# Both channel halves of the mamba convolution as shifted matmuls on TensorE

## The diff under test

The tap-scaled weights are made for all 256 channels instead of 128, and the tap table in SBUF grows from 128 x 4 x 128 to 128 x 4 x 256 floats. Both channel halves are now computed by four shifted matmuls each, so a block's projection has 10 matmuls where it had 7. The multiply-adds on DVE, the two copies on ACT, the buffers `xp`, `conv` and `conv_w`, and the waits between them are gone; ACT's Silu of the second half reads PSUM directly, behind that of the first half.

```diff
--- before.py
+++ after.py
@@ -801,11 +801,10 @@
         self.w_out = sb("w_out", [P, IC, D])
         self.w_b = sb("w_b", [P, IC, DS])
         self.w_c = sb("w_c", [DS, DI])
-        self.conv_w = sb("conv_w", [P, IC, DC])
         self.conv_b = sb("conv_b", [P, IC])
-        self.taps = sb("taps", [P, DC, P])
+        self.taps = sb("taps", [P, DC, DI])
         loads = [(self.w_in, "w_in"), (self.w_out, "w_out"), (self.w_b, "w_b"), (self.w_c, "w_c"),
-                 (self.conv_w, "conv_w"), (self.conv_b, "conv_b"), (self.taps, "conv_taps")]
+                 (self.conv_b, "conv_b"), (self.taps, "conv_taps")]
         self.loaded, self.to_load = net.sem("mb_w_loaded", ctx), 16 * len(loads)
         start_loads(net, loads, self.loaded)
 
...
@@ -921,17 +917,6 @@
                     c["mi_stats"].wait(dve, b + 1)
                     in_ln.chain(dve, c, b, stats[1])
 
-                def convolve(b):
-
-                    c["tap_ready"].wait(dve, b + 1)
-                    for j in range(DC - 1):
-                        ins = dve.scalar_tensor_tensor(out=conv[:, :], in0=xp[:, j:j + S], scalar=conv_w[:, 1, j:j + 1],
-                                                       in1=conv[:, :], op0=ALU.mult, op1=ALU.add)
-                        if j < DC - 2:
-                            c["conv_step"].by(ins)
-                            c["conv_step"].wait(dve, b * (DC - 2) + j + 1)
-                    c["conv_ready"].by(ins)
-
                 def scan(b):
                     c["taken_ready"].wait(dve, b + 1)
                     c["y_ready"].wait(dve, b)
@@ -950,9 +935,9 @@
 
                 dve.wait_ge(held.loaded, held.to_load)
                 for j in range(DC):
-                    last = dve.tensor_tensor(taps[:, j, :], taps[:, j, :], w_in[:, 0:P], ALU.mult)
+                    last = dve.tensor_tensor(taps[:, j, :], taps[:, j, :], w_in[:, 0:DI], ALU.mult)
                 last.then_inc(folded, 1)
-                dve.wait_ge(padded, 6)
+                dve.wait_ge(padded, 5)
                 for s in range(first, B + 1):
                     if there(s - 1):
                         add(s - 1)
@@ -964,8 +949,6 @@
                         add_normed(s + 4)
                     if there(s):
                         gate_y(s)
-                    if there(s + 2):
-                        convolve(s + 2)
                     if s < 0 and there(s + 5):
                         combine_first(s + 5)
 
@@ -976,24 +959,15 @@
                     c["z_ready"].wait(act, b - 1)
                     c["xt_ready"].by(act.activation(xt[b % 2][:, LEAD_IN:], t_ps[:, :], ACT.Copy))
 
-                def silu_c0(b):
+                def silu_c(b):
                     c["z_ready"].wait(act, b + 1)
                     c["u_ready"].wait(act, b - 1)
-                    c["c0_ready"].by(act.activation(xc[b % 2][:, 0, :], z_ps[:, 0, :], ACT.Silu, bias=conv_b[:, 0:1]))
-
-                def copy_xp(b):
-                    c["conv_ready"].wait(act, b)
-                    c["xp_ready"].by(act.activation(xp[:, LEAD_IN:], z_ps[:, 1, :], ACT.Copy))
-                    c["c1_ready"].wait(act, b)
-                    c["tap_ready"].by(act.activation(conv[:, :], z_ps[:, 1, :], ACT.Copy, scale=conv_w[:, 1, DC - 1:DC]))
+                    for ch in range(IC):
+                        c[f"c{ch}_ready"].by(act.activation(xc[b % 2][:, ch, :], z_ps[:, ch, :], ACT.Silu, bias=conv_b[:, ch:ch + 1]))
 
                 def silu_z(b):
                     c["gated_ready"].wait(act, b - 1)
                     c["gate_ready"].by(act.activation(gate[b % 2][:, :, :], z_ps[:, IC:, :], ACT.Silu))
-
-                def silu_c1(b):
-                    c["conv_ready"].wait(act, b + 1)
-                    c["c1_ready"].by(act.activation(xc[b % 2][:, 1, :], conv[:, :], ACT.Silu, bias=conv_b[:, 1:2]))
 
                 def take(b):
                     c["u_ready"].wait(act, b + 1)
...
@@ -1012,8 +984,7 @@
                         c["turned"].wait(act, s + 2)
                         in_ln.normalise(act, c, s + 3, xn[(s + 3) % 2], net.x[:, tiles_of(s + 3), :])
                     if there(s + 2):
-                        silu_c0(s + 2)
-                        copy_xp(s + 2)
+                        silu_c(s + 2)
                         silu_z(s + 2)
                     if there(s + 3):
                         copy_xt(s + 3)
@@ -1032,10 +1003,11 @@
                 def project(b):
                     c["xt_ready"].wait(pe, b + 1)
                     c["gate_ready"].wait(pe, b)
-                    c["tap_ready"].wait(pe, b)
-                    for j in range(DC):
-                        pe.matmul(z_ps[:, 0, :], taps[:, j, :], xt[b % 2][:, j:j + S], start=j == 0, stop=j == DC - 1)
-                    for ch in range(1, 2 * IC):
+                    for ch in range(IC):
+                        for j in range(DC):
+                            pe.matmul(z_ps[:, ch, :], taps[:, j, ch * P:(ch + 1) * P], xt[b % 2][:, j:j + S],
+                                      start=j == 0, stop=j == DC - 1)
+                    for ch in range(IC, 2 * IC):
                         last = pe.matmul(z_ps[:, ch, :], w_in[:, ch * P:(ch + 1) * P], xt[b % 2][:, LEAD_IN:],
                                          start=True, stop=True)
                     c["z_ready"].by(last)
...
@@ -1934,8 +1906,7 @@
     a["w_out"] = i["L0_attn_w_out"].reshape(IC, P, D).transpose(1, 0, 2)
     a["w_b"] = i["L0_attn_w_B"].reshape(IC, P, DS).transpose(1, 0, 2)
     a["w_c"] = i["L0_attn_w_C"]
-    a["conv_w"] = i["L0_attn_conv_w"].reshape(IC, P, DC).transpose(1, 0, 2)
-    a["conv_taps"] = rows(np.ascontiguousarray(i["L0_attn_conv_w"][:P, 0, :].T))
+    a["conv_taps"] = rows(np.ascontiguousarray(i["L0_attn_conv_w"][:, 0, :].T))
     a["conv_b"] = i["L0_attn_conv_b"].reshape(IC, P).T
     w = i["L1_attn_w_attn"]
     q, k, v = np.split(w[:, :2048], [1024, 1536], 1)
```

More of the change, by code:

```diff
@@ L824, in combine_mamba @@
         xt = [sb(f"xt{u}", [P, LEAD_IN + S]) for u in range(2)]
-        xp = sb("xp", [P, LEAD_IN + S])
-        conv = sb("conv", [P, S])
         xc = [sb(f"xc{u}", [P, IC, S]) for u in range(2)]
@@ L839, in combine_mamba @@
         padded, folded = net.sem("mb_padded", ctx), net.sem("mb_folded", ctx)
-        names = ("first_added used scaled x_ready turned xt_ready z_ready xp_ready tap_ready conv_step conv_ready c0_ready c1_ready "
+        names = ("first_added used scaled x_ready turned xt_ready z_ready c0_ready c1_ready "
                  "gate_ready u_ready taken_ready state_ready y_ready gated_ready o_ready added")
@@ L846, in combine_mamba @@
         w_in, w_out, w_b, w_c, taps = held.w_in, held.w_out, held.w_b, held.w_c, held.taps
-        conv_w, conv_b = held.conv_w, held.conv_b
+        conv_b = held.conv_b
         first = -5
@@ L876, in _ @@
                     pool.memset(xt[u][:, 0:LEAD_IN], 0.0).then_inc(padded, 1)
-                pool.memset(xp[:, 0:LEAD_IN], 0.0).then_inc(padded, 1)
                 pool.memset(keep[:, :], KEEP).then_inc(padded, 1)
@@ L880, in _ @@
                     pool.memset(ln.minus_half[:, :], -0.5).then_inc(padded, 1)
-                pool.wait_ge(padded, 6)
+                pool.wait_ge(padded, 5)
                 for s in range(first, B):
@@ L1003, in _ @@
                 act.wait_ge(held.loaded, held.to_load)
-                act.wait_ge(padded, 6)
+                act.wait_ge(padded, 5)
                 for s in range(first, B):
-                    if there(s + 1):
-                        silu_c1(s + 1)
                     if there(s + 4):
@@ L1067, in _ @@
                 pe.wait_ge(folded, 1)
-                pe.wait_ge(padded, 6)
+                pe.wait_ge(padded, 5)
                 for s in range(first, B):
```

## What the kernel has to compute

```python
# mamba block (L0_attn): d_inner 256, d_conv 4, state 16; x is (8, 512, 128) here
xz = x @ w_in                       # 128 -> 512
xp, z = jnp.split(xz, 2, axis=-1)   # 256 channels each
xc = lax.conv_general_dilated(xp.transpose(0, 2, 1), conv_w, window_strides=(1,), padding=[(d_conv - 1, 0)],
                              dimension_numbers=('NCH', 'OIH', 'NCH'), feature_group_count=d_inner)
xc = silu((xc + conv_b[None, :, None]).transpose(0, 2, 1))
def step(h, xt):
    h = h * 0.9 + 0.1 * (xt @ w_B)
    return (h, h @ w_C)
_, ys = lax.scan(step, h0, xc.transpose(1, 0, 2))
y = ys.transpose(1, 0, 2) * silu(z)
return y @ w_out

# the whole net
x = x + 0.5 * _L0_ffn_ref(_layernorm(x), ...)     # top-2 of 8 experts
x = x + _L0_attn_ref(_layernorm(x), ...)          # the block above
x = x + 0.5 * _L0_ffn_ref(_layernorm(x), ...)
x = x + 0.5 * _L1_ffn_ref(_layernorm(x), ...)     # top-1 of 8 experts
x = x + _L1_attn_ref(_layernorm(x), ...)          # power attention
x = x + 0.5 * _L1_ffn_ref(_layernorm(x), ...)
```

## Where the time went without the edit

| what | value |
|---|---|
| time, three runs | 1995.71 us median, 1992.84 to 1995.83 |
| the profiled execution: its own time | 1997.1 us |
| the profiled execution: its span | 1995.3 us |
| busy: PE, DVE, ACT, POOL | 1452.8, 1317.3, 1044.1, 698.6 us |
| mamba stage, first and last projection matmul (PE) | 275.4 and 388.4 us |
| shifted matmuls L1037 | 64 records, median 592 ns |
| multiply-adds L928 (DVE) | 24, median 752 ns |
| copies L986 and L988 (ACT) | 8 each, median 588 and 688 ns |

### Profiler output for the unedited kernel

How to read it: one execution, slowest core, us unless ns; L and a number is a source line. 1 busy time by engine, 2 the same in 40 slices (tenths; PEclk the granted TensorE clock), 3 DMA queues, 4 the chain that set the end, 5 groups by cost and what they waited for, 6 DMA issues and landing times. The chain is left out here.

```text
span 1995.3 us, 30803 instructions
## 1 busy us (share of the span) xinstructions
PE 1452.8 (73%) x9624; PEld 1093.0 (55%) x9624; DVE 1317.3 (66%) x2549; ACT 1044.1 (52%) x2612; POOL 698.6 (35%) x689
## 2 busy tenths in 40 slices
PE   2599637955995227845888888888888888875790
PEld 2499613444995227843555555555555555545690
DVE  3665357546653755453888888888888888874551
ACT  2366425424664334643666666666666666653460
POOL 0287377002873715250222222222222122220526
PEclk9699858976997558956999999999999999995795
DMA  5022411010221232210000000000000000001123
GB/s 189 26 69 73 143 40 33 1 48 24 68 75 47 73 91 57 53 41 1 1 1 1 1 1 1 1 1 1 1 1 1 1 1 1 1 1 43 50 58 84
DMA packets 72459, 70.04 MB, mean 35 GB/s; under 512 B 12352, under 2 KB 63568, under 8 KB 72048
## 3 DMA queue, kind: packets, MB, share of 16 engines
q0 software_dynamic: 13312, 27.29, 5.4%
q1 hardware_dynamic: 58704, 31.35, 5.4%
q10 hardware_dynamic: 288, 9.47, 1.2%
HBM read 42.90 MB, written 25.17 MB: 34 GB/s over the span
## 5 line engine op out<-in xcount | busy, mean ns | idle before, releaser
L618 POOL DMA_INDIRECT m_xg<-xn_rows,m_row_of x224 | 252.6, 1128 | 414.4 <-POOLq L187 309.6
L661 ACT ACTIVATE m_hid<-m_h_ps,m_wb 128x128 f32<-128x128 f32 x896 | 255.5, 368 | 133.8 <-PE m_h_ps L687 133.1
L635 DVE COPY m_wb<-l_experts 128x1156 f32 x224 | 187.9, 840 | 168.9 <-DVE m_ys L647 154.7
L1622 ACT ACTIVATE pa_a<-pa_a 128x1024 f32<-128x1024 f32 (+1 forms) x192 | 168.6, 909 | 212.6 <-DVE pa_a L1527 212.6
L1601 POOL TENSOR_TENSOR pa_y_rstd<-pa_sq_sum,pa_head_eps 128x8 f32<-128x8 f32 x64 | 13.5, 211 | 663.1 <-DVE pa_sq_sum L1567 663.1
L687 PE MATMUL m_h_ps<-m_xg_t,m_wb 128*128 128x128 f32 x1792 | 244.1, 281 | 1.3 <-ACT m_xg_t L655 0.6
L695 PE MATMUL m_y_ps<-m_wb,m_hid 128*128 128x128 f32 x1792 | 239.4, 277 | 1.3 <-ACT m_hid L661 1.3
L687 PEld LDWEIGHTS m_h_ps<-m_xg_t,m_wb 128*128 128x128 f32 x1792 | 224.3, 197 | 3.5 <-issue 2.7
L695 PEld LDWEIGHTS m_y_ps<-m_wb,m_hid 128*128 128x128 f32 x1792 | 220.5, 194 | 2.1 <-ACT m_hid L661 2.1
L1744 PE MATMUL pa_s_ps<-pa_q_t,pa_k_t 64*128 64x512 f32 (+3 forms) x1024 | 191.0, 469 | 23.3 <-DVE pa_top_row L1547 22.0
L1527 DVE SCALAR_TENSOR_TENSOR pa_a<-pa_s_ps,pa_decay 128x1024 f32<-128x1024 f32 (+1 forms) x192 | 193.8, 1038 | 8.2 <-PE pa_s_ps L1744 8.2
(11 more groups left out here) (274 smaller groups left out, 2788.5 us busy)
## 6 DMA issues: line engine op xcount, KB each, us to landing
y_slots<-m_ys SPq DMA_DIRECT2D x224, 64.0 KB, 1.5
l_experts<-in_l_experts_dram ACTq DMA_DIRECT2D x2, 4624.0 KB, 14.5
xn_rows<-m_xn SPq DMA_DIRECT2D x24, 256.0 KB, 2.3
m_xg<-xn_rows,m_row_of POOLq DMA_INDIRECT x224
m_yl<-y_slots,m_slot_of POOLq DMA_INDIRECT x128, 2.5
xn_rows<-m_cm_xn SPq DMA_DIRECT2D x8, 256.0 KB, 2.4
out_dram<-stream SPq DMA_DIRECT2D x8, 256.0 KB, 2.4
mb_yl<-y_slots,m_slot_of POOLq DMA_INDIRECT x64, 2.5
```

The lines of the kernel that those rows point to most:

```text
L618: pool.indirect_dma_start(xg[j % R][:, :], None, net.xn_rows, bass.IndirectOffsetOnAxis(ap=row_of[:, j:j + 1], axis=0)).then_inc(gathered[ ...
L635: c["w_ready"].by(dve.tensor_copy(wb[j % W_RING][:, :], flat(experts.weights[:, bass.ds(e, 1), :])))
L661: last = act.activation(hid[j % 2][:, k, :], h_ps[j % 2][:, k, :], ACT.Gelu, bias=wb[j % W_RING][:, B1_AT + k:B1_AT + k + 1])
L1622: c[f"squared_{part}"].by(act.activation(cols, cols, ACT.Square))
```

## Timing with the edit

About level: a run takes 0.3% more time than it did.

The changed kernel takes 2002.72 us (median of 20 runs, 1998.78 to 2004.88) against 1996.66 us before (20 runs, 1992.84 to 1998.79): 6.1 us longer, ratio 1.003 with a 95% interval of 1.0023 to 1.0037. The profiled executions are 8 us apart (spans 2003.2 and 1995.3 us); that of the changed kernel was the slowest of its 20 runs (2004.88 us).

The account below looks back on a forecast made before the run. The prediction took PE to bound the mamba stage's last part: four projections at 2.58 us add 10.3 us to 1995.7, about 2006 us, with other terms near nothing. It forecast 2005.5 us, range 2001 to 2010.

Parts of the forecast that it names:

- The price of a matmul by its distance from the next: PE-bound last part of the mamba stage: six added PE records at 0.43 us each cost 2.58 us per block.
- DVE's and ACT's removed work gives nothing back in the PE-bound part: Last part of the mamba stage: removing DVE's 2.32 us of multiply-adds per block and two ACT copies gives nothing back.
- The earlier blocks give nothing back: First four blocks, paced by POOL's gathers: the added 2.58 us should vanish in gaps, with no gain forecast.
- A PE that rests less wins about 1 us by its clock: First four blocks: a PE resting less may win, by a higher clock, about as much as the possible 1 us cost.
- The cost of up to 1 us for the added matmuls in these blocks: First four blocks: the added 2.58 us vanishes in gaps or costs 1 us in one of them.
- The loads at the head put at nothing: Loading and folding: the larger tap table costs a fraction of a microsecond, off the path.
- The rival, that relief of DVE and ACT brings the early blocks forward by more than PE loses: Mamba stage: PE work fills gaps before 345 us, kernel ends at about 1990 us; faster by over 0.2% given 0.05.

## Review

### Why the prediction was right, and where its sum was not

The kernel became 6.1 us slower (1996.66 to 2002.72 us) where about 10 us slower was forecast. The main cause of the outcome is the one forecast: in the last blocks of the mamba stage PE is busy without a gap, and each block got three matmuls more, six records at a distance of 0.43 us. The loop went from 12.31 to 14.89 us, and four such projections make 10.3 us. With PE's three matmuls alone, and DVE and ACT as they were, the kernel took 2008.46 us, 13 us over the kernel before, which took 1995.45 us in the same series. With those matmuls left out of the changed kernel it took 1988.76 us, 6.7 us under it.

Point by point:

- **The price of a matmul by its distance from the next: right.** 2.58 us a block was forecast and measured in the loop, and behind the last projection with PE's three matmuls alone (49.59 us to the next stage's first transpose, 47.01 before). By duration (592 ns each) six records would have been put at 3.55 us.
- **DVE's and ACT's removed work gives nothing back in the PE-bound part: right.** Without the three matmuls but with DVE and ACT relieved, the three steps between the fifth and the eighth projection took 36.94 us, to the hundredth what they took before. DVE's 2.3 us of multiply-adds had run beside PE's own work.
- **The earlier blocks give nothing back: wrong, by 3 us.** The prediction said that POOL's gathers pace them and took POOL's pace for fixed. It is not: some of POOL's small operations and gathers ran longer while DVE did its multiply-adds, each of which reads two SBUF tiles. From the first operation of POOL's normalisation factor (L780, then L782) to the next gather it took 2.39 us under them and 1.49 us without. Three steps of the pipeline took 50.10 us before, 47.92 us after, 50.29 us with PE's three matmuls alone, and 48.04 us with DVE and ACT relieved alone. So 2 of the 3 us come from taking work off DVE and ACT. That it is the overlap of DVE with POOL is read from the durations; DVE and ACT were not relieved one at a time. By the Trainium skill, page SBUF — State Buffer, section "SBUF: two separate sides", DVE and GpSimd (the engine called POOL here) share a port pair that one of them holds for a whole instruction, and a DVE operation with two SBUF inputs takes it against a GpSimd operation that reads SBUF. The trace agrees in that the median of POOL's L782 is 442 ns before and 200 ns after, but not every operation was held up: the L780 that began at 308.40 us, under multiply-adds that ran from 306.80 to 309.17, took 1.05 us, as without them.
- **A PE that rests less wins about 1 us by its clock: right.** That is the other 0.95 us. From the turn before the fifth projection to that projection PE needed 6.88 us at a granted clock of 0.60 before, and 5.93 us at 0.71 after. With PE's three matmuls alone it was 5.96 us at 0.71. With DVE and ACT relieved alone it was 5.64 us at 0.74, so the change could have won it by either of its parts. The cost of up to 1 us for the added matmuls in these blocks did not show: the turn came 2.00 us earlier with them and 1.89 us earlier without.
- **The loads at the head put at nothing: wrong, by 4.9 us there.** The prediction looked at the larger tap table (256 to 512 KB), which indeed cost nothing to issue (0.49 us before, 0.45 us after), and not at the load that went. With one load fewer the last issue at the head took 0.47 us instead of 5.29 us, and the layer norm behind it began at 18.44 instead of 23.30 us. Putting only that 4 KB load back, unread, brought the 5.39 us back and the kernel to 2006.88 us. Merging two loads of the kernel before removed the wait (0.44 us) and gave 1992.14 us against 1995.45. In the traces of all six kernels the issue takes over 5 us with ten loads and under 0.5 us with nine. The whole kernel did not gain all of it: merging the loads gave 3.3 us by the medians (0.2 to 4.2 us by the interval), and putting the load back cost the changed kernel 4.2 us by the medians of two series.
- **The rival, that relief of DVE and ACT brings the early blocks forward by more than PE loses: right in kind, too small.** It gave 3 us against 10.3, in the traces.

The forecast of the sum was thus near because its one large term was right; two gains of 2.9 and 4.9 us were missing. 10.3 - 2.9 - 4.9 gives 2.5 us, and 6.1 were measured. These 3.6 us are open, and it is in part luck that they brought the time back toward the forecast. In the pair of profiled executions, of which the changed kernel's was its slowest, 2.5 us lie in the stage's tail: from the last projection to the first transpose of the next stage it took 52.1 us where 47.0 + 2.6 = 49.6 was due, at a granted clock of 0.67 from 397 to 418 us. The same stage with the load put back took 49.7 us there, at 0.78 from 403 to 421 us. That tail is not the matmuls' doing: with DVE and ACT relieved alone, and no matmul added, it took 50.1 us where 47.0 was due, at 0.65 from 385 to 407 us. Another 3.6 us lie behind the stage (1565.5 before, 1569.0 after), in code that the change does not touch. That part was 1567.8 us with the load put back, 1562.1 with the loads merged, 1564.4 with PE's matmuls alone and 1566.9 with the relief alone, so one trace each can't tell a steady effect from the scatter of executions.

The medians point the same way: the kernels with PE's three matmuls and the load kept lie 11.4 and 13.0 us over the kernel before (2006.88 and 2008.46 against 1995.45), where the terms give 10.3 - 2.9 = 7.4 and 10.3 - 0.8 = 9.5 us. The two kernels without added matmuls lie over their terms too, but by less: with the loads merged 3.3 us were won where about 5 were due, and with the relief alone 6.7 us where 4.9 + 3.1 = 8.0 were due. Some 2 us may come with the matmuls and 1 to 2 us with the shorter head; no row of these traces names either.

### What to carry to other kernels

Price added matmuls on a full PE by the distance between them in a stretch at the same clock, and count only the blocks in which PE never rests. Before calling work on another engine free to remove, look at what its neighbours do in the same microseconds: an engine off the critical path can lengthen the instructions of the one that is on it. And read what a diff does to the list of loads at the head, their number as well as their bytes: one 4 KB load moved the whole head by 5 us here, and the kernel by 3 to 4 us by the medians, about a third of the matmuls' price.

### What the runs showed of the hardware that was not expected

- Behind the input load nine further loads went out on one queue in 0.3 to 0.9 us each, and a tenth held the queue for 5.28 to 5.39 us (three traces). With nine in all, none did (0.44 to 0.47 us, three traces), although in two of these three the tap table was 256 KB larger. Its issue began at 17.3 to 17.8 us in all six.
- A 128x4 operation on POOL took about 200 ns without DVE's multiply-adds and up to 0.74 us while DVE ran 128x512 multiply-adds with two SBUF sources; the gather's issue behind the longest of them took 1.46 us, and 1.02 us at the same place without the multiply-adds. Not all of it is DVE's doing: gathers of 1.2 us and one of 2.4 to 2.5 us stand in both kernels.
- Two traces with the same program in the stage had its tail at granted clocks of 0.67 and 0.78, and it was 2.4 us longer in the first (52.1 against 49.7 us).
- Behind 4.14 us of rest PE did 24 records in 6.88 us at a mean granted clock of 0.60, and behind 0.33 us of rest the same 24 in 5.93 us at 0.71.
